# A gated recurrence on one core: the input weights move to ScalarE's DMA queue

**Profiler page.** The page is one execution under the profiler, slowest core; times in us unless marked ns, Lnnn a source line. Parts: engine busy times, 40 slices in busy tenths (PEclk is TensorE's granted clock), DMA queues, the critical chain, the costliest instruction groups (busy, mean ns, idle before and its releaser), DMA issues.

```text
span 889.1 us, 50368 instructions
## 1 busy us (share of the span) xinstructions
PE 792.5 (89%) x20808; PEld 711.7 (80%) x20808; DVE 577.9 (65%) x3229; ACT 391.0 (44%) x2188; POOL 10.0 (1%) x25
## 2 busy tenths in 40 slices
PE   4999989999999999998999999999999989999997
PEld 3888888888888888888888888888888888888887
DVE  6666666666666666666666666666666666666665
ACT  4444444444444444444444444444444444444443
POOL 4000000000000000000000000000000000000000
PEclk9555555555555555555555555555555555555555
DMA  2000000000000000000000000000000000000000
GB/s 93 3 12 12 12 12 12 0 12 12 12 12 0 12 12 12 12 12 0 12 12 12 12 0 12 12 12 12 9 2 12 12 12 12 0 12 12 12 6 6
DMA packets 10231, 10.26 MB, mean 12 GB/s; under 512 B 1264, under 2 KB 9712, under 8 KB 10224
## 3 DMA queue, kind: packets, MB, share of 16 engines
q1 hardware_dynamic: 9936, 10.10, 3.5%
q10 hardware_dynamic: 288, 0.07, 0.0%
HBM read 5.97 MB, written 4.19 MB: 11 GB/s over the span
## 4 chain that ended last, share of the span: by engine, by line
PE 62%; DVE 16%; ACT 16%; issue 5%; DMA 0%; ACTq 0%; DVEq 0%
PE bank_r L530 30%; PE bank_z L530 18%; DVE highs L403 15%; PE bank_c L542 14%; ACT bank_mix L303 10%; ACT bank_mix L307 6%; DVE tops L332 0%; DMA h_sb<-h 0%; PE bank_c L475 0%; PE bank_r L475 0%; PE bank_z L475 0%; ACT wi L282 0%; DVE powers L339 0%; ACT xsplit L261 0%; DVE shrink L342 0%
## 5 line engine op out<-in xcount | busy, mean ns | idle before, releaser
L530 PEld LDWEIGHTS bank_r<-highs,ws 128*128 128x128 f16 x4096 | 148.2, 105 | 162.5 <-DVE highs L403 162.4
L530 PE MATMUL bank_r<-highs,ws 128*128 128x8 f16 x4096 | 191.6, 170 | 82.0 <-DVE highs L403 39.0
L398 DVE TENSOR_TENSOR_SCAN bank_memory<-reset_row,bank_c 128x48 f32<-128x48 f32 x512 | 134.4, 263 | 183.5 <-ACT reset_row L299 183.5
L403 DVE TENSOR_TENSOR_SCAN highs<-bank_mix,carry 128x48 f16<-128x48 f32 x512 | 131.6, 257 | 120.0 <-ACT bank_mix L307 120.0
L323 ACT ACTIVATE carry<-carry 128x16 f32<-128x16 f32 x512 | 115.8, 226 | 204.9 <-DVE carry L405 199.2
L530 PE MATMUL bank_z<-highs,ws 128*128 128x8 f16 x4096 | 181.6, 168 | 0.0
L299 ACT ACTIVATE reset_row<-bank_r 128x16 f32<-128x16 f32 x512 | 98.5, 192 | 161.2 <-PE bank_r L530 161.2
L530 PEld LDWEIGHTS bank_z<-highs,ws 128*128 128x128 f16 x4096 | 148.8, 104 | 0.0
L303 ACT ACTIVATE bank_mix<-bank_z 128x16 f32<-128x16 f32 x512 | 86.0, 168 | 120.0 <-PE bank_z L530 120.0
L530 PE MATMUL bank_r<-pairs,ws 128*128 128x8 f16 x2048 | 137.7, 173 | 0.0
L542 PE MATMUL bank_c<-pairs,ws 128*128 128x16 f16 x2048 | 137.0, 188 | 0.0
(11 more groups left out here) (71 smaller groups left out, 705.3 us busy)
## 6 DMA issues: line engine op xcount, KB each, us to landing
X<-x SPq DMA_DIRECT2D x33, 128.0 KB, 2.0
y<-X SPq DMA_DIRECT2D x32, 128.0 KB, 1.7
ws<-w_state SPq DMA_DIRECT2D x2, 384.0 KB, 3.7
wi<-w_input SPq DMA_DIRECT2D x2, 384.0 KB, 5.4
bias<-bias ACTq DMA_DIRECT2D x1, 64.0 KB, 4.2
h_sb<-h ACTq DMA_DIRECT2D x1, 8.0 KB, 3.5
```

The source lines that it names most:

```text
L398: nc.vector.tensor_tensor_scan(memory, reset_row[:, :], memory_sums(par, sg), 0.0, ALU.mult, ALU.add).then_inc(memory_ready, 1)
L403: nc.vector.tensor_tensor_scan(highs[:, new, :], mix_row, carry[:, q, :], 0.0, ALU.mult, ALU.add).then_inc(high_ready, 1)
L530: last = nc.tensor.matmul(step_sums(gate, par, sg, o), weights(ws, part, kc, gate, o), half_columns(half, q, kc), start=False, stop=True, ...
```

**Old kernel.**

| | us |
|---|---|
| median of 3 runs | 893.77 |
| the profiled execution, its own time | 894.29 |
| its span in the trace | 889.1 |
| PE busy in the span | 792.5 (89%) |
| DVE busy | 577.9 (65%) |
| ACT busy | 391.0 (44%) |
| POOL busy | 10.0 (1%) |

**Task.**

```python
# x: (8, 512, 256) float32, h0: (8, 256); w_W: (512, 512), wx_W and wh_W: (256, 256)
def step(h, x_t):
    fused = sigmoid(concatenate([x_t, h], axis=-1) @ w_W + w_b)
    hidden_state, output_state = split(fused, 2, axis=-1)
    memory_state = x_t @ wx_W + wx_b + hidden_state * (h @ wh_W + wh_b)
    h_new = output_state * h + (1.0 - output_state) * tanh(memory_state)
    return (h_new, h_new)
_, hs = scan(step, h0, swapaxes(x, 0, 1))       # 512 steps
return x + swapaxes(hs, 0, 1)
```

**Change tried.** The two loads of the input weights leave the SyncE queue. ScalarE issues them between its loads of h0 and of the bias. On the SyncE queue, x now follows the state weights.

```diff
@@ block.sync @@
             for kc in range(KC):
                 sp.dma_start(ws32[:, kc, :], w_state[:, kc, :]).then_inc(state_weights_in[kc], 16)
-            for kc in range(KC):
-                sp.dma_start(wi32[:, kc, :], w_input[:, kc, :]).then_inc(input_weights_in[kc], 16)
             load(0, 0, x_first_in)
             load(1, 1, x_in)
@@ block.scalar @@
             act.dma_start(h0_sb[:, :], h0.rearrange("p k b -> p (k b)")).then_inc(h0_in, 16)
+            for kc in range(KC):
+                act.dma_start(wi32[:, kc, :], w_input[:, kc, :]).then_inc(input_weights_in[kc], 16)
             act.dma_start(bias32[:, :], bias).then_inc(bias_in, 16)
```

**Forecast.** The prediction took the serial prologue chain, waiting for the state weights with the DMA engines full, as the bound. Sharing cost 1.6 us, less bias packets that no longer compete: 1.4 us later, so 895.2 us, range 893.8 to 896.4.

**After the run.** The edit hardly moved the run time (+0.27%).

The changed kernel takes 896.20 us (median of 11 runs, 895.97 to 896.57), the kernel before 893.83 us in the same comparison (11 runs, 893.39 to 894.35). The ratio is 1.0027, 95% interval 1.0017 to 1.0036: slower by about 2.4 us. The span of the profiled execution went from 889.1 to 891.7 us.

What follows compares the result with a forecast made beforehand.

Steps and rivals of the forecast that it cites:

- The input weights and x were not waited for: Prologue: input weights land by about 7.8, VectorE reaches them at 8.3; x's copy waits for its scale; earlier loads save nothing.
- State weights would land later because the second queue shares the DMA engines: Prologue: 0.6 MB of input weights ahead of the last state weights, 1.6 us; less bias packets, chain starts 1.4 us later.
- It just fits: Prologue: bias lands perhaps 2.3 us later; GpSimd's work, ended at 11.46, needed at 12.88, fits as the chain is later.

**Why the prediction was right in its direction and time, and wrong about the cause.**

The prediction gave 895.2 us, range 893.8 to 896.4, with a chance of 0.60 for a change within 0.2% and 0.37 for slower by more. The kernel took 896.20 us against 893.83, slower by 0.27% (ratio 1.0017 to 1.0036, so the border of 0.2% lies inside the interval). The time lies in the range, 1.0 us above the figure given, but it came there in part by luck, as the last point below shows.

**The main cause is the late bias.** The change put the bias behind 768 KB of input weights on ScalarE's queue. GpSimd's first work on it moved from 5.47 to 8.11 us, and its scaling and splitting of the last piece of state weights from 8.28-11.46 to 10.91-14.81. There VectorE does operations with two inputs in SBUF, and the two engines waited for each other: x_unit (the scale of the inputs, one column) took VectorE 0.58 instead of 0.22 us, its first split of x 1.73 instead of 0.28 us. With nothing changed in the kernel before but the bias made late, behind the input weights on SyncE's queue, the time was 896.10 us against 893.62, with the state weights on time. With the bias put ahead of the input weights in the changed kernel it was 894.29 us, and its span 889.1 us, that of before.

- **The input weights and x were not waited for: right.** VectorE came to the input weights at 8.3 us when they had landed near 7.8. The change could gain nothing there, and no part of the chain got shorter.
- **State weights would land later because the second queue shares the DMA engines: right, but mis-sized.** The prediction put 0.6 MB of input weights in front of the last state weights and charged all of them, 1.4 us net. Measured, the last state weights landed at 5.85 instead of about 5.2, VectorE's second maximum began at 5.87 instead of about 5.24 (its end at 6.18 less its 0.94 us), and the stage behind it about 0.6 us later. The amount was near: by 5.85 us ScalarE's queue had moved 0.52 MB, nearly all of it input weights. What was left out is that the kernel before paid for part of it too: when its last state weights landed, SyncE's own queue had moved 1.05 MB, of which 0.79 are state weights and the other 0.26 input weights. In all, 1.40 MB had moved instead of 1.12. The page "DMA: Bandwidth & Descriptors" of the Trainium skill, section "Issuing engines are not separate DMA queues", says that DMAs of several issuing engines run on the same 16 DMA engines and interleave. The trace agrees: from 4.0 to 5.0 us SyncE's queue moved 0.19 MB and ScalarE's 0.23.
- **"It just fits": the step that failed.** The prediction saw that the bias would be 2.3 us later (measured: GpSimd began with it 2.64 us later) and asked only whether GpSimd would be done when TensorE needs it. It kept the lengths of both engines' operations as they were in the kernel before, where GpSimd was done at 11.46, just after VectorE had come to x_unit (11.26), ahead of its longer operations with two inputs. Shifted in among those, GpSimd's 1.64 us became 2.36, and VectorE's 0.28 became 1.73, so GpSimd ended 3.35 us later (14.81) though it had begun only 2.64 us later. With GpSimd's two operations cut to 8 of 768 columns, the bias as late as ever, the kernel took 894.23 us, and both VectorE operations had their short times again.
- **TensorE's wait for GpSimd is not the cause, though the profile names it.** It shows 3.24 us of waiting for GpSimd ahead of the first input product. With that wait moved to just ahead of the loop, the product started 1.05 us sooner and the time stayed, at 896.24 us, because TensorE then waited 1.17 us for VectorE's split.
- **The two parts don't add up.** Late state weights alone cost 0.6 us of span (889.7 against 889.1, in the kernel with GpSimd's short operations), late bias alone 2.4 (891.5), both together 2.6 (891.7). When GpSimd sets the end of x_unit, VectorE's late arrival is hidden behind it. The prediction's total came close by luck: a term too large (1.4 for 0.6) stood in for one that was missing (2.0).

The page "SBUF — State Buffer" of the Trainium skill, section "Who interferes with whom", says that a VectorE instruction with two SBUF inputs contends with a GpSimd instruction that reads SBUF, that one with at most one SBUF input outside the two-port modes does not, and that the shared ports are an exclusive lock. The trace agrees: the maxima (one input) kept 0.94 us a piece beside GpSimd; x_unit and the split (two inputs) ended 0.01 and 0.16 us behind GpSimd's operations; and GpSimd's second operation had 1.50 us left after VectorE's ended. A VectorE operation with one input on 2 columns was held up as well (0.33 us instead of 0.17); no run here shows in which mode it ran.

**What to carry to other kernels.**

When a transfer moves to another queue, look at what stands behind it there, however small: here 64 KB of bias behind 768 KB cost 2.4 us, while the moved weights themselves cost 0.6 us at most. An engine with slack can't be shifted in time for free if it and the critical engine can hold each other up: check which operations of GpSimd and VectorE will then overlap, and don't take their lengths from a place where they overlapped with others or with none. When transfers of two queues share the DMA engines, charge only what moves ahead of the awaited one in addition to what did before: here 0.28 MB, not 0.6. And a wait that stands last on an engine is tested by moving it: if the time stays, it wasn't the cause.

**What the runs showed of the hardware that was not expected.**

- VectorE and GpSimd waited for each other by whole operations even where VectorE had a single column to do: x_unit took 0.16 us without a GpSimd operation beside it, 0.58 and 1.08 us with one, and ended within 0.01 us of it. In the profile the waiting is counted as busy time of the operation, so VectorE looks busy (577.9 us before, 579.9 after) rather than idle.
- A VectorE operation on 1 column with one input (powers, L339, 0.15 us at 11.23) was not held up by GpSimd's L242, which ran from 10.91 to 12.38. The same operation on 2 columns took 0.33 us in the kernel before, ending at 7.16 with GpSimd's L234 at 7.14, and 0.17 us in the changed kernel without GpSimd beside it.
- ScalarE's queue began with its large transfer much later than the 0.4 us between the issues: by 3.5 us it had moved 0.01 MB and SyncE's 0.44 (h0's small packets stand ahead of the input weights there). From 4.0 to 5.0 us it then moved somewhat more than SyncE's, 0.23 MB against 0.19. Together that is 412 GB/s. With the weights on one queue it was 377 in the kernel before and 396 with the bias made late, so no run shows that a second queue by itself makes the DMA engines faster.
- TensorE's granted clock did not matter. In the profile of before it was 1.00 (2.4 GHz) up to 20 us, where TensorE had been busy for 3.3 of the last 4 us, 0.58 from 20 to 24, and 0.50 (1.2 GHz) from 24 on; in that of after it stood at 1.00 throughout. The mean of the loop's commonest matmul is 170 and 171 ns, and from the start of the loop to the end of the span it is 872.9 us in both. Of the 11 runs of the changed kernel, those at 1.00 took 896.03 to 896.44 us, those at 0.51 took 895.97 to 896.57 us.
